# Three places for a slot's expert weights, taken from the dense layer's buffers, and loads asked for three slots ahead

## The edit

The four dense experts' buffers become the sparse passes' places. `wb1` and `wb2` are allocated per expert, each with the packed layout of a slot's weights; the dense layer's `w1_hi`, `w1_lo` and `w2` are views of them, and the passes use the first three (NB = 3). `gy`, the gathered rows, gets a buffer of its own, whose halves hold the packed weights on their way to DRAM. The table's flag compares with the slot three before; the first three slots of a pass always load. SyncE waits for the end of the dense layer before the first load, and asks for both weights of slot g + 3 in slot g's turn.

```diff
+    NB = 3
-        w1_hi = sb("w1_hi", [P, E, F], fp32r)
-        w1_lo = sb("w1_lo", [P, E, F], fp32r)
+        wb1 = [sb(f"wb1_{e}", [P, W1C], fp32r) for e in range(E)]
+        wb2 = [sb(f"wb2_{e}", [P, W2C]) for e in range(E)]
+        w1_hi, w1_lo = ([t[:, k * F:(k + 1) * F] for t in wb1] for k in range(2))
-        w2 = sb("w2", [P, E, FC, D])
-        wb1 = [sb(f"wb1_{i}", [P, W1C], fp32r) for i in range(2)]
-        wb2 = [sb(f"wb2_{i}", [P, W2C]) for i in range(2)]
+        w2 = [t[:, 0:FC * D].rearrange("p (c h) -> p c h", h=D) for t in wb2]
-        gy = w2[:].rearrange("p e c h -> p (e c h)").rearrange("p (r k h) -> p r k h", r=RING, k=2)
+        gy = sb("gy", [P, RING, 2, D])
+        staged = [gy[:, i * RING // 2:(i + 1) * RING // 2].rearrange("p r k h -> p (r k h)") for i in range(2)]
...
             def load_wb1(s):
                 p = s // NS
-                if s >= 2:
-                    sp.wait_ge(act_gelu, 2 * s - 2)
+                if s >= NB:
+                    sp.wait_ge(act_gelu, 2 * (s - NB) + 2)
                 row, e, fresh = entries[s]
-                sp.dma_start(wb1[s % 2][:].bitcast(fp32),
+                sp.dma_start(wb1[s % NB][:].bitcast(fp32),
...
             def load_wb2(s):
                 p = s // NS
-                if s >= 2:
-                    sp.wait_ge(dve_ys, s - 1)
+                if s >= NB:
+                    sp.wait_ge(dve_ys, s - NB + 1)
...
+            sp.wait_ge(dve_y, NG * E + 2)
             for s in range(3):
                 fetch(s)
-            load_wb1(0)
-            load_wb2(0)
-            load_wb1(1)
+                load_wb1(s)
+                load_wb2(s)
             for p in range(NP):
                 g0 = p * NS
-                load_xs(g0)
-                load_xs(g0 + 1)
-                load_wb2(g0 + 1)
-                load_xs(g0 + 2)
-                load_wb1(g0 + 2)
+                for s in range(g0, g0 + 3):
+                    load_xs(s)
                 for k in range(NS):
                     g = g0 + k
                     if g + 3 < NP * NS:
                         fetch(g + 3)
                     if k > 0:
                         store_y(g - 1)
-                        if g + 1 < NP * NS:
-                            load_wb2(g + 1)
                     if k + 3 < NS:
                         load_xs(g + 3)
-                    if k + 1 < NS and g + 3 < NP * NS:
+                    if g + 3 < NP * NS:
                         load_wb1(g + 3)
+                        load_wb2(g + 3)
...
-            act.dma_start(w2[:], w2_dram[0].rearrange("e (c p) h -> p e c h", p=P)).then_inc(ld_w2, 16)
+            for e in range(E):
+                act.dma_start(w2[e], w2_dram[0, e].rearrange("(c p) h -> p c h", p=P)).then_inc(ld_w2, 16)
...
-                own(V.tensor_tensor(tab[r % 2][:, 2:NS, 2], t_e[:, 2:NS], t_e[:, 0:NS - 2], ALU.not_equal))
+                own(V.tensor_tensor(tab[r % 2][:, NB:NS, 2], t_e[:, NB:NS], t_e[:, 0:NS - NB], ALU.not_equal))
```

More of the change, by code:

```diff
@@ L285, in attention_and_experts_kernel @@
         st_pk = [sem(f"st_pk{i}") for i in range(2)]
-        ld_wb1 = [sem(f"ld_wb1_{i}") for i in range(2)]
-        ld_wb2 = [sem(f"ld_wb2_{i}") for i in range(2)]
+        ld_wb1 = [sem(f"ld_wb1_{i}") for i in range(NB)]
+        ld_wb2 = [sem(f"ld_wb2_{i}") for i in range(NB)]
         ld_xs = [sem(f"ld_xs{i}") for i in range(3)]
@@ L465, in _ @@
                 sp.wait_ge(dve_pack, m + 1)
-                sp.dma_start(pk1_d[m, :, 0:2 * F], wb1[m % 2][:, 0:2 * F].bitcast(fp32)).then_inc(st_pk[m % 2], 16)
+                sp.dma_start(pk1_d[m, :, 0:2 * F], staged[m % 2]).then_inc(st_pk[m % 2], 16)
             entries = {}
@@ L485, in load_wb1 @@
                 p = s // NS
-                if s >= 2:
-                    sp.wait_ge(act_gelu, 2 * s - 2)
+                if s >= NB:
+                    sp.wait_ge(act_gelu, 2 * (s - NB) + 2)
                 row, e, fresh = entries[s]
-                sp.dma_start(wb1[s % 2][:].bitcast(fp32),
+                sp.dma_start(wb1[s % NB][:].bitcast(fp32),
                              pk1_d[p // 2 * E:p // 2 * E + E][bass.ds(e, 1)].rearrange("o p f -> p (o f)"),
-                             cond=(fresh != 0)).then_inc(ld_wb1[s % 2], 16)
+                             cond=(fresh != 0)).then_inc(ld_wb1[s % NB], 16)
             def load_wb2(s):
                 p = s // NS
-                if s >= 2:
-                    sp.wait_ge(dve_ys, s - 1)
+                if s >= NB:
+                    sp.wait_ge(dve_ys, s - NB + 1)
                 row, e, fresh = entries[s]
-                sp.dma_start(wb2[s % 2][:],
+                sp.dma_start(wb2[s % NB][:],
                              pk2_d[p // 2 * E:p // 2 * E + E][bass.ds(e, 1)].rearrange("o p f -> p (o f)"),
-                             cond=(fresh != 0)).then_inc(ld_wb2[s % 2], 16)
+                             cond=(fresh != 0)).then_inc(ld_wb2[s % NB], 16)
             def load_xs(s):
@@ L625, in gelu @@
                         ins = A.activation(hid[s % 2][:, f, 0:W], bank[(2 * s + i) % NH_PS][:, (f % 2) * W:(f % 2 + 1) * W],
-                                           ACT.Gelu, bias=wb1[s % 2][:, 2 * F + f:2 * F + f + 1].bitcast(fp32))
+                                           ACT.Gelu, bias=wb1[s % NB][:, 2 * F + f:2 * F + f + 1].bitcast(fp32))
                     ins.then_inc(act_gelu, 1)
@@ L957, in place_w1 @@
                 own.wait()
-                own(V.tensor_copy(w1_hi[:, e], w1_g[:]))
+                own(V.tensor_copy(w1_hi[e], w1_g[:]))
                 own.wait()
-                own(V.tensor_tensor(w1_lo[:, e], w1_g[:], w1_hi[:, e].bitcast(fp32), ALU.subtract), dve_w1)
+                own(V.tensor_tensor(w1_lo[e], w1_g[:], w1_hi[e].bitcast(fp32), ALU.subtract), dve_w1)
             def pack(m):
                 le = E + m
-                w1_g, to = w1_gs[m % 2], wb1[m % 2]
+                w1_g, to = w1_gs[m % 2], staged[m % 2]
                 own(V.tensor_scalar(w1_g[:], w1_raw[:, le // E, le % E], cols[:, COL_G + le:COL_G + le + 1],
@@ L970, in pack @@
                     dve.wait_ge(st_pk[m % 2], 16 * (m // 2))
-                own(V.tensor_copy(to[:, 0:F], w1_g[:]))
+                own(V.tensor_copy(to[:, 0:F].bitcast(fp32r), w1_g[:]))
                 own.wait()
-                own(V.tensor_tensor(to[:, F:2 * F], w1_g[:], to[:, 0:F].bitcast(fp32), ALU.subtract), dve_pack)
+                own(V.tensor_tensor(to[:, F:2 * F].bitcast(fp32r), w1_g[:], to[:, 0:F], ALU.subtract), dve_pack)
             def group(n):
@@ L1247, in keep_y @@
                 ins = V.tensor_tensor(ysb[:, s % 3], ys_ps[:, 0:W].rearrange("p (t h) -> p t h", h=D),
-                                      wb2[s % 2][:, FC * D:W2C].unsqueeze(1).to_broadcast([P, 2, D]), ALU.add)
+                                      wb2[s % NB][:, FC * D:W2C].unsqueeze(1).to_broadcast([P, 2, D]), ALU.add)
                 if j is None and q is None:
@@ L1596, in hidden @@
                         pe.wait_ge(act_h[max(j for j in range(FC) if h_ps[E - 1][j] is h_ps[e][f])], n * E + 1)
-                    hi, lo = (x[:, e, f * P:(f + 1) * P] for x in (w1_hi, w1_lo))
+                    hi, lo = (x[e][:, f * P:(f + 1) * P] for x in (w1_hi, w1_lo))
                     T.matmul(h_ps[e][f][:], hi, xT_hi[n % 2][:], start=True, stop=False)
@@ L1603, in outputs @@
                 pe.wait_ge(dve_y, n * E + e + 1)
-                pe.wait_ge(ld_w2, 16)
+                pe.wait_ge(ld_w2, 16 * E)
                 for t in range(GT):
@@ L1609, in outputs @@
                         ins = T.matmul(y_ps[e % 2][:, t * D:(t + 1) * D], hid[e % 2][:, f, t * P:(t + 1) * P],
-                                       w2[:, e, f], start=(f == 0), stop=(f == FC - 1))
+                                       w2[e][:, f], start=(f == 0), stop=(f == FC - 1))
                 ins.then_inc(pe_y, 1)
@@ L1710, in slot_hidden @@
             def slot_hidden(s):
-                pe.wait_ge(ld_wb1[s % 2], 16 * (s // 2 + 1))
+                pe.wait_ge(ld_wb1[s % NB], 16 * (s // NB + 1))
                 pe.wait_ge(dve_lo, s + 1)
@@ L1717, in slot_hidden @@
                         o = bank[(2 * s + i) % NH_PS][:, (f % 2) * W:(f % 2 + 1) * W]
-                        hi, lo = (wb1[s % 2][:, c + f * P:c + (f + 1) * P] for c in (0, F))
+                        hi, lo = (wb1[s % NB][:, c + f * P:c + (f + 1) * P] for c in (0, F))
                         T.matmul(o, hi, xT_hi[s % 2][:, 0:W], start=True, stop=False)
@@ L1726, in slot_outputs @@
                 r = p + 1
-                pe.wait_ge(ld_wb2[s % 2], 16 * (s // 2 + 1))
+                pe.wait_ge(ld_wb2[s % NB], 16 * (s // NB + 1))
                 if s > 0:
@@ L1734, in slot_outputs @@
                         ins = T.matmul(ys_ps[:, t * D:(t + 1) * D], hid[s % 2][:, f, t * P:(t + 1) * P],
-                                       wb2[s % 2][:, f * D:(f + 1) * D], start=(f == 0), stop=(f == FC - 1))
```

(1 more changed line is left out.)

## What the kernel has to compute

```python
def _moe_layer(x, rw, rb, g, b, w1, b1, w2, b2):      # L=4 layers, E=4 experts, H=128, F=512, K=2
    probs = softmax(einsum('bsh,he->bse', x, rw) + rb)
    vals, idx = top_k(probs, K)
    vals = vals / vals.sum(-1)
    xe = xhat[None] * g[:, None, None, :] + b[:, None, None, :]     # xhat: x normalised
    h = gelu(einsum('ebsh,ehf->ebsf', xe, w1) + b1)
    y = einsum('ebsf,efh->ebsh', h, w2) + b2
    return einsum('bse,ebsh->bsh', comb, x[None] + y)               # comb: vals at idx, else 0

return x + attention(xn) + moe_layers(xn)
```

## The kernel as it stood

| | |
|---|---|
| median of 3 runs | 1065.19 us (1063.03 to 1066.31) |
| the profiled execution, its own time | 1063.03 us |
| its span in the trace | 1061.3 us |
| TensorE matmul busy | 855.5 us (81% of the span) |
| VectorE busy | 684.9 us (65%) |
| ScalarE busy | 438.1 us (41%) |
| mean granted TensorE clock | 0.913 of full speed |
| data moved by DMA | 134.52 MB, mean 127 GB/s |
| queue q1 (the loads and stores that SyncE asks for, among others) | 107.01 MB, its packets 31.9% of 16 engines' span |

### Its profile

The page is one execution under the profiler, slowest core; times in us unless marked ns, Lnnn a source line. Parts: engine busy times, 40 slices in busy tenths (PEclk is TensorE's granted clock), DMA queues, the critical chain, the costliest instruction groups (busy, mean ns, idle before and its releaser), DMA issues.

```text
span 1061.3 us, 19404 instructions
## 1 busy us (share of the span) xinstructions
PE 855.5 (81%) x6119; PEld 781.6 (74%) x6119; DVE 684.9 (65%) x2676; ACT 438.1 (41%) x1086; POOL 435.1 (41%) x464
## 2 busy tenths in 40 slices
PE   5999998879849987698878888699886998789910
PEld 2869988769739886587867887688875887678910
DVE  7837897597634666666867866478675776545312
ACT  4434553332304652544533552445542535454500
POOL 4101011610500263563646556264663726473056
PEclk8999998999869999899998998799997999989965
DMA  9993100210235243352442453324634643457322
GB/s 291 415 364 84 41 18 23 80 40 2 80 120 152 71 142 100 116 160 77 130 136 75 143 184 98 115 85 153 185 105 123 189 127 91 132 170 235 87 60 74
DMA packets 117686, 134.52 MB, mean 127 GB/s; under 512 B 14560, under 2 KB 89424, under 8 KB 117584
## 3 DMA queue, kind: packets, MB, share of 16 engines
q1 hardware_dynamic: 104056, 107.01, 31.9%
q0 software_dynamic: 12288, 25.19, 7.7%
q10 hardware_dynamic: 1240, 1.08, 0.4%
HBM read 136.49 MB, written 58.74 MB: 184 GB/s over the span
## 4 chain that ended last, share of the span: by engine, by line
PE 62%; DVE 18%; issue 7%; DMA 5%; POOL 3%; ACT 2%; SPq 1%; DVEq 0%; POOLq 0%; ACTq 0%
PE bank L1734 17%; PE bank L1609 8%; PE bank L1719 5%; PE bank L1721 4%; PE bank L1720 4%; PE bank L1786 3%; PE bank L1700 2%; DMA xs<-xs_d 2%; PE bank L1598 2%; DMA w<-ys_d,idx 2%; PE bank L1599 2%; PE bank L1600 2%; DVE rem L935 2%; POOL xs_d L791 1%; PE bank L1615 1%
## 5 line engine op out<-in xcount | busy, mean ns | idle before, releaser
L625 ACT ACTIVATE hid<-bank,wb 128x256 f32<-128x256 f32 x456 | 180.5, 474 | 286.3 <-PE bank L1721 286.2
L783 POOL DMA_INDIRECT w<-ys_d,idx x192 | 185.3, 965 | 166.0 <-DMA ys_d<-ysb 110.3
L1734 PE MATMUL bank<-wb,hid 128*128 128x128 f32 x1824 | 232.7, 282 | 7.2 <-issue 7.2
L1734 PEld LDWEIGHTS bank<-wb,hid 128*128 128x128 f32 x1824 | 223.3, 198 | 18.1 <-issue 17.0
L791 POOL DMA_INDIRECT xs_d<-xh,idx x192 | 189.6, 987 | 111.2 <-issue 52.0
L1719 PE MATMUL bank<-xT_hi,wb 128*128 128x256 f32 x456 | 146.0, 320 | 42.7 <-issue 41.3
L1721 PE MATMUL bank<-xT_lo,wb 128*128 128x256 f32 x456 | 136.4, 299 | 0.0
L1720 PE MATMUL bank<-xT_hi,wb 128*128 128x256 f32 x456 | 136.3, 299 | 0.0
L607 ACT ACTIVATE hid<-bank,bias 128x512 f32<-128x512 f32 x128 | 85.0, 688 | 117.9 <-PE bank L1600 117.8
L1236 DVE TENSOR_TENSOR xT_lo<-bank,xT_hi 128x256 fp32r<-128x256 f32 x114 | 47.3, 419 | 132.5 <-ACT xT_hi L632 115.2
L1719 PEld LDWEIGHTS bank<-xT_hi,wb 128*128 128x128 f32 x456 | 94.3, 207 | 49.2 <-issue 47.7
(11 more groups left out here) (275 smaller groups left out, 1431.5 us busy)
## 6 DMA issues: line engine op xcount, KB each, us to landing
wb<-pk_d SPq DMA_DIRECT2D x114, 514.0 KB
wb<-pk_d SPq DMA_DIRECT2D x114, 320.0 KB
xs<-xs_d SPq DMA_DIRECT2D x114, 128.0 KB
ys_d<-ysb SPq DMA_DIRECT2D x114, 128.0 KB, 1.9
xs_d<-xs SPq DMA_DIRECT2D x2, 4608.0 KB, 27.4
ys_d<-xs SPq DMA_DIRECT2D x2, 4608.0 KB, 34.8
pk_d<-wb SPq DMA_DIRECT2D x12, 512.0 KB, 3.2
raw<-in_L_ffn_w SPq DMA_DIRECT2D x4, 1024.0 KB, 7.7
```

What stands on the lines that cost most here:

```text
L625: ins = A.activation(hid[s % 2][:, f, 0:W], bank[(2 * s + i) % NH_PS][:, (f % 2) * W:(f % 2 + 1) * W], ACT.Gelu, bias=wb1[s % 2][:, 2 * F ...
L783: G.indirect_dma_start(out=gy[:, t % RING, k], out_offset=None, in_=ys_d[r % 2][:, :], in_offset=bass.IndirectOffsetOnAxis(ap=idx[r % 2][: ...
L1734: ins = T.matmul(ys_ps[:, t * D:(t + 1) * D], hid[s % 2][:, f, t * P:(t + 1) * P], wb2[s % 2][:, f * D:(f + 1) * D], start=(f == 0), stop= ...
```

## Measured

Change in run time: +2.0%.

| | before | after |
|---|---|---|
| median | 1064.43 us, 4 runs (1063.03 to 1066.31) | 1088.62 us, 4 runs (1078.24 to 1089.73) |
| profiled execution, its span | 1063.03, 1061.3 us | 1089.65, 1087.9 us |
| TensorE matmul busy | 855.5 us | 866.1 us |
| mean granted TensorE clock | 0.913 | 0.901 |
| DMA | 134.52 MB | 151.60 MB |

The change makes the kernel slower: ratio 1.0204 (95% interval 1.0139 to 1.0270). The first rows answer to the earlier trace rows: the waits of TensorE after (line, waited for, us in total, times, longest). L1717 is the first product, L1732 the second, L1698 the transposes of the token block.

A forecast was written before the change was run, and what follows sets the result against it. The prediction took TensorE to set the pace in the sparse passes, idling on waits for weights. Its sum was 1065.2 - 27 + 4 + 7.5, about 1050 us, range 1033 to 1069.

The forecast's parts named there:

- 27 us won: Sparse passes: two thirds of about 41 us of supposed weight waits return, as VectorE uses the rest for chained attention work.
- 11.5 us lost: Pass starts: 4 us at the first pass plus 7.5 us at the five later starts, from weights ahead of tokens.
- TensorE's unexplained idle stretches: Sparse passes: 28 stretches before the first product, 41.3 us, read as slots waiting for weights; the longest, 3.77 us, should vanish.
- The 7.2 us before the second product: Sparse slots: 4 TensorE stretches before the second product, 7.2 us, also read as waits for weights.
- Ended by nothing visible: TensorE's record in the sparse passes: an idle stretch with no visible releaser was taken as a slot waiting for its weights.
- the copies of the first tokens: Pass starts: one stretch each, about 1.24 us, from ScalarE then VectorE copies, not a load; six make 7.4 us and stay.
- 1.5 us each, 7.5 in all: Five later pass starts: the third slot's second weights, 320 KB, and a longer request list stand ahead of the first tokens.
- 4 us were charged: First pass start: the first token block waits an estimated 4 us more, with 2,502 KB of weights ahead instead of 1,348.
- The way to the other side: Transfers lack room for 50% more weights; late third loads hold up tokens, pass starts grow 3 us and more: 1072 us; slower 0.15.
- The token waits it named: Same queue: an expert change's late third load holds up token blocks, so the removed waits return as token waits.

## Looking back

### Why the prediction was wrong

**The main cause of the slowdown** is the place of one request in SyncE's queue, which is worked off in order. The change moved the second weights' request, with its wait for the slot's output, ahead of the store and of the token blocks. With that request put back behind them, and everything else of the change kept (three places, 66 loads instead of 46, first weights three slots ahead), the kernel took 1067.1 us, ratio 1.0018 (0.9996 to 1.0039), against 1.0204 for the change. Two thirds and more of it come from the five pass starts: with the request ahead only there the kernel took 1082.6 us (1.0154), with it ahead only within the passes 1072.2 us (1.0072). At the pass starts the cost has two halves. In the profiled execution with the request ahead only there, 20.1 us longer than that of the kernel before, TensorE stood idle for 10.2 us more at the five starts, and was busy for 10.0 us more with the same instructions, at a mean granted clock of 0.900 instead of 0.913.

The forecast was 1050 us: 27 us won from 1065 and 11.5 us lost. The kernel took 1088.62 us: nothing was won, and the loss came to 24 us.

**The step that failed: TensorE's unexplained idle stretches before a slot's first product were read as waits for weights**, 41 us, of which 27 were to come back. They are waits for VectorE. A slot's product waits for its weights and then for the low part of its tokens, which VectorE computes behind routing and attention work; each of the 29 stretches (42.6 us) ends 0.10 to 0.15 us behind the end of that operation. With 34 of the 46 loads of each kind left out of the kernel before, the stretches stayed at 41.7 us and the time at 0.9982 (0.9958 to 1.0006). So the change had next to nothing to win: the weights were there in time with two places. The 7.2 us before the second product stayed too; all four end 0.10 us behind VectorE's output of the slot before. "Ended by nothing visible" says that the profile could not name a releaser, not that the releaser is the one transfer without a landing time. The operation that ended just before each product tells which wait it was.

The Trainium skill, Perfetto Trace Analysis, section Optimization Strategy, says to take the gaps and find the semaphore waited for and the instruction that updates it; here that leads to VectorE, with 0.10 to 0.15 us between. The same section says that a gap which repeats can mean too few buffers. This case does not bear that out for the weights' buffers: with three places instead of two the gaps stayed, 37.2 us against 41.3.

**Of each stretch at a pass start about 1.24 us was read as the copies of the first tokens:** right, it is 1.24 us in every pass but the first, where it is 1.29, before and after.

**At the later pass starts 1.5 us each, 7.5 in all, were charged for 320 KB and more requests ahead of the first tokens:** the mechanism is right, the size is not. The stretches grew by 1.7 to 2.3 us, 10.0 us in all: at a mean some 0.6 us of later request and 1.4 us of longer landing. But the request ahead at the pass starts alone cost 16.4 us. The sum had no term for the clock, which fell with the longer idle time there (19.5 us at the five starts before, 29.4 after): some 30 us more were spent at the lower of its two levels, and TensorE's busy time grew from 855.5 to 866.1 us. In every kernel with the request ahead at the pass starts the profiled execution was granted 0.896 to 0.901, in every other 0.912 to 0.918. What in the idle time makes the clock fall was not isolated. That later tokens land behind earlier weights agrees with the Trainium skill, DMA: Bandwidth & Descriptors, section Queues, rings and completion order, by which each DMA engine takes a queue's descriptors in order: at the third pass's start 3.68 us behind 320 KB, 2.07 us without.

**At the first pass 4 us were charged:** it is 1.6 us. The first load is asked for 2.4 us earlier (301.69 instead of 304.12 us), in part because table reads and loads now alternate. The size is uncertain: among the profiled executions the first sparse product starts at 311.6 to 314.6 us with the old start and at 315.8 to 319.4 us with the new one.

**Missing from the sum: the order within a pass.** The store is now asked for 1.51 us behind its output instead of 0.03, and the next token block behind that. That costs little where a slot takes 6 us; in the last pass, where half the slots took 3.4 to 3.5 us before, the 18 slots grew from 75.7 to 84.7 us. No single cause gives that: it is 77.6 us with the new order and few loads, 78.9 us with the old order and 66 loads, and 79.1 us with the new order within the pass and 66 loads but the old order at its start. With all three it is 84.7 us, of which TensorE is busy 74.3 us at a granted clock of 0.93, instead of 71.2 us at 0.98 with the start put back.

**The way to the other side** was seen, but with the wrong ground. It said that the transfers have no room for 50% more weights. The loads alone, 66 instead of 46 in the kernel before, gave 1.0005 (0.9985 to 1.0026). The token waits it named did come, from the order.

The 6.0 us that the slots within the first five passes lost go with the clock as well: in the second to fourth pass TensorE is busy 5.8 us longer with the same instructions, at 0.92, 0.89 and 0.94 instead of 0.94, 0.91 and 0.96, and with the pass starts put back the five passes take 532.9 us again (532.8 before).

What stays open: what in the longer idle time lowers the clock, and why two of the five stretches between passes grew by 2 to 3 us more still when the request was ahead at the pass starts only.

### What to carry to other kernels

Before a buffer is added, find what ended the idle time it is to remove: the operation, on any engine, that ended just before. A wait that names no releaser is a question, not a transfer. And where one engine issues all transfers in order, a prefetch that waits for its place belongs behind the requests that the next slot needs now; asked for earlier, it holds them up twice: by what comes to stand behind its wait (in the slot looked at closely 0.35 us of its own and 0.81 us of table reads) and by its bytes.

### What the runs showed of the hardware

A few microseconds of idle TensorE cost more than themselves here: with the request ahead at the pass starts alone, 10.2 us more of idle time at five starts came with 10.0 us more of busy time for the same instructions, and the mean granted clock fell from 0.913 to 0.900. The largest fall of one start was from 0.77 to 0.67. A transfer whose condition fails costs SyncE about 0.08 us, one that runs mostly 0.33 to 0.36 us.
